# Gated norm of a state-space layer: seam in three parts, root on ScalarE, coefficient off VectorE, second level split

## The edit

- The seam, its gate, the sum with the own terms, the squares and the turns go in three parts of 256, 128 and 128 channels, each with a PSUM bank of its own. A part waits for the units of its own channels only.
- The turns and the four slabs of the projection alternate on TensorE. The six warming multiplications between the turns are gone. The last slab is copied by VectorE, the others by ScalarE.
- The root of the gated norm is a logarithm and an exponential on ScalarE in place of a power on GpSimd; the table with both is loaded ahead of the squares.
- The coefficient is made by ScalarE (product) and GpSimd (sum with D) in place of one instruction of VectorE.
- The three products of the second level are split 2 + 1 around a turn, its gating on VectorE comes one weighing later, and GpSimd adds it in two halves of the channels.

```diff
+        SEAM_PARTS = (slice(0, 2 * P), slice(2 * P, 3 * P), slice(3 * P, 4 * P))
-        SEAM_BANKS = (7, 2)
+        SEAM_BANKS = (7, 2, 6)
-        YZT_BANKS = (5, 0)
+        YZT_BANKS = (5, 5, 0, 4)
...
# TensorE
             def seam(g):
                 pe.wait_ge(past_taps[HALO], len(UNITS) - 2 + g)
-                pe.wait_ge(past_src_ready, past_units(len(UNITS) - 2 + 2 * g))
+                pe.wait_ge(past_src_ready, past_units(len(UNITS) - 2 + g))
...
             past_by_token(7)
-            level(1)
+            level(1, slice(0, 2))
             past_by_token(8)
+            level(1, slice(2, 3))
             past_by_token(9)
+            def yz_turned(g):
+                pe.wait_ge(yz_ready, g + 1)
+                for m in range(SEAM_PARTS[g].start // P, SEAM_PARTS[g].stop // P):
+                    mm = pe.transpose(PS[:, YZT_BANKS[m], m % 2 * P:(m % 2 + 1) * P], yz[:, m * P:(m + 1) * P], ident[:, :])
+                mm.then_inc(yzT_ps, 1)
+
+            def layer_out(m):
+                if m == MZ - 1:
+                    pe.wait_ge(yzT_dve, 1)
+                else:
+                    pe.wait_ge(yzT_sb, 1 if m < 2 else 2)
+                return pe.matmul(PS[:, 3, 0:D], yzT[:, m, :], w_out[:, m, :], start=(m == 0), stop=(m == MZ - 1))
+
             seam(0)
             seam(1)
-            pe.wait_ge(past_taps[HALO], len(UNITS))
-            for i in range(2):
-                keep_warm(WARM_GATE[i])
-                pe.wait_ge(yz_ready, i + 1)
-                for m in range(2 * i, 2 * i + 2):
-                    mm = pe.transpose(PS[:, YZT_BANKS[i], m % 2 * P:(m % 2 + 1) * P], yz[:, m * P:(m + 1) * P], ident[:, :])
-                mm.then_inc(yzT_ps, 1)
+            seam(2)
+            yz_turned(0)
             pe.wait_ge(w_out_ready, MZ)
-            for m in range(MZ):
-                pe.wait_ge(yzT_sb, m // 2 + 1)
-                mm = pe.matmul(PS[:, 3, 0:D], yzT[:, m, :], w_out[:, m, :], start=(m == 0), stop=(m == MZ - 1))
-            mm.then_inc(o1_ps, 1)
+            yz_turned(1)
+            layer_out(0)
+            yz_turned(2)
+            layer_out(1)
+            layer_out(2)
+            layer_out(3).then_inc(o1_ps, 1)
...
# ScalarE
             act.activation(junk[:, :], cb_diag[:, :], ACT.Copy, accum_out=cbd[:, :]).then_inc(diag_sum, 1)
+            act.wait_ge(diag_sum, 1)
+            act.activation(coef[:, :], dt_own[:, 0, :], ACT.Copy, scale=cbd[:, :]).then_inc(coef_ready, 1)
             unit_silu(5)
...
             scale_w_out(3)
+            act.preload_act_table_set("natural_log_exp_and_others")
...
             squares(0)
-            for i in range(2):
-                act.wait_ge(yzT_ps, i + 1)
-                act.activation(yzT[:, 2 * i:2 * i + 2, :], ..., ACT.Copy).then_inc(yzT_sb, 1)
+            act.wait_ge(yzT_ps, 1)
+            act.activation(yzT[:, 0:2, :], ..., ACT.Copy).then_inc(yzT_sb, 1)
             squares(1)
+            act.wait_ge(yzT_ps, 2)
+            act.activation(yzT[:, 2, :], PS[:, YZT_BANKS[2], 0:P], ACT.Copy).then_inc(yzT_sb, 1)
+            squares(2)
+            act.wait_ge(sq_ready, 3)
+            act.wait_ge(ms_ready, 1)
+            act.activation(ms[:, 2:3], ms[:, 2:3], ACT.Ln, bias=ms[:, 3:4]).then_inc(ms_log, 1)
+            act.wait_ge(ms_log, 1)
+            act.activation(rms[:, :], ms[:, 2:3], ACT.Exp, scale=-0.5).then_inc(rms_ready, 1)
...
-            act.preload_act_table_set("natural_log_exp_and_others")
             layer_deviation(ln2, mv2, ve2, rs2, rs2_ready)
...
# GpSimd
             pool.wait_ge(coef_ready, 1)
+            pool.tensor_tensor(coef[:, :], coef[:, :], d_skip[:, :], ALU.add).then_inc(coef_ready, 1)
+            pool.wait_ge(coef_ready, 2)
             pool.tensor_tensor(heads(own_term[:, :]), heads(xs_own[:, :]), over_head(coef[:, :]), ALU.mult)\
...
-            for lv in range(NL - 1):
-                pool.wait_ge(own_sum, lv + 3)
-                pool.wait_ge(term_ready, lv + 2)
-                pool.tensor_tensor(y_own[:, :], y_own[:, :], terms[:, lv, :], ALU.add).then_inc(own_sum, 1)
+            pool.wait_ge(own_sum, 3)
+            pool.wait_ge(term_ready, 2)
+            pool.tensor_tensor(y_own[:, :], y_own[:, :], terms[:, 0, :], ALU.add).then_inc(own_sum, 1)
+            pool.wait_ge(own_sum, 4)
+            pool.wait_ge(term_ready, 3)
+            for half in (slice(0, HID // 2), slice(HID // 2, HID)):
+                pool.tensor_tensor(y_own[:, half], y_own[:, half], terms[:, 1, half], ALU.add).then_inc(own_sum, 1)
...
-            pool.wait_ge(ms_ready, 1)
-            pool.tensor_tensor(rms[:, :], ms[:, 0:1], mhalf[:, 0:1], ALU.pow).then_inc(rms_ready, 1)
...
# VectorE
             unit_conv(6)
-            dve.wait_ge(in_rows, 16)
-            dve.wait_ge(diag_sum, 1)
-            dve.scalar_tensor_tensor(coef[:, :], dt_own[:, 0, :], cbd[:, :], d_skip[:, :], ALU.mult, ALU.add)\
-               .then_inc(coef_ready, 1)
             unit_tap(7, 2)
...
             gated_level(0)
             weigh_past(7)
+            weigh_past(8)
             gated_level(1)
-            weigh_past(8)
             weigh_past(9)
...
-            gate(0)
-            add_own(0)
-            gate(1)
-            add_own(1)
+            for g in range(len(SEAM_PARTS)):
+                gate(g)
+                add_own(g)
             dve.wait_ge(sq_ready, 2)
-            dve.scalar_tensor_tensor(ms[:, 0:1], ms[:, 0:1], EPS, ms[:, 1:2], ALU.add, ALU.add).then_inc(ms_ready, 1)
+            dve.scalar_tensor_tensor(ms[:, 3:4], ms[:, 0:1], EPS, ms[:, 1:2], ALU.add, ALU.add).then_inc(ms_ready, 1)
+            dve.wait_ge(yzT_ps, 3)
+            dve.tensor_copy(yzT[:, 3, :], PS[:, YZT_BANKS[3], P:2 * P]).then_inc(yzT_dve, 1)
```

More of the change, by code:

```diff
@@ L52 @@
 UNIT_BANKS = (6, 7, 2)
-WARM_START, WARM_GATE, WARM_NORM, WARM_MASK, WARM_ROUTE, WARM_VALUES, WARM_HEADS = (11, 2, 2, 2), (2, 1), 7, 2, 6, (1, 4), (1, 2)
+WARM_START, WARM_NORM, WARM_MASK, WARM_ROUTE, WARM_VALUES, WARM_HEADS = (11, 2, 2, 2), 7, 2, 6, (1, 4), (1, 2)
 PAIR_AT = [sum(B - d for d in range(lag)) for lag in range(B)]
@@ L134, in decoder_layer @@
         st, mv, ve, rs, shift = sb("st", B, C, 6), sb("mv", B, C, 2), sb("ve", B, C), sb("rs", B, C), sb("shift", 1)
-        mhalf, eps_col, one_col, before_own = sb("mhalf", C), sb("eps_col", 1), sb("one_col", 1), sb("before_own", P)
+        eps_col, one_col, before_own = sb("eps_col", 1), sb("one_col", 1), sb("before_own", P)
         hT, hT_own = sb("hT", KD, B, L), sb("hT_own", KD, P)
@@ L152, in decoder_layer @@
         y_own, yz_seam, yz, yz_sq, ms, rms = sb("y_own", HID), sb("yz_seam", HID), sb("yz", HID), sb("yz_sq", HID), \
-            sb("ms", 2), sb("rms", 1)
+            sb("ms", 4), sb("rms", 1)
         yzT, x1 = sb("yzT", MZ, P), sb("x1", D)
@@ L196, in decoder_layer @@
             "past_tok_ps seam_ps yz_seam_ready yz_ready sq_ready ms_ready rms_ready")
-        past_src_ready = sem("past_src_ready")
+        past_src_ready, ms_log, yzT_dve = sem("past_src_ready"), sem("ms_log"), sem("yzT_dve")
         yzT_ps, yzT_sb, w_out_ready, o1_ps, x1_ready = sems("yzT_ps yzT_sb w_out_ready o1_ps x1_ready")
@@ L212, in decoder_layer @@
         LEVEL_BANKS = (5, 1, 1)
-        SEAM_BANKS = (7, 2)
-        HALF_HID = HID // 2
+        SEAM_PARTS = (slice(0, 2 * P), slice(2 * P, 3 * P), slice(3 * P, 4 * P))
+        SEAM_BANKS = (7, 2, 6)
         TOK_BANKS = (4, 0)
-        YZT_BANKS = (5, 0)
+        YZT_BANKS = (5, 5, 0, 4)
         X2_BANK, K_BANK, O3_BANK = 3, 2, 7
@@ L440, in past_products_turned, with level @@
                 mm.then_inc(cb_past_ps, 1)
-            def level(lv):
+            def level(lv, slots=slice(None)):
                 pe.wait_ge(cbm_ready, 1)
@@ L449, in level @@
                 mine = SLOTS_OF[lv]
-                for s in mine:
+                for s in mine[slots]:
                     pe.wait_ge(src_ready, s + 1) if s < NS else pe.wait_ge(xsd_ready, 1)
@@ L453, in level @@
                                    start=(s == mine[0]), stop=(s == mine[-1]))
-                mm.then_inc(level_ps, 1)
+                if s == mine[-1]:
+                    mm.then_inc(level_ps, 1)
             def past_by_token(n):
@@ L474, in seam @@
                 pe.wait_ge(past_taps[HALO], len(UNITS) - 2 + g)
-                pe.wait_ge(past_src_ready, past_units(len(UNITS) - 2 + 2 * g))
+                pe.wait_ge(past_src_ready, past_units(len(UNITS) - 2 + g))
+                part = SEAM_PARTS[g]
                 pe.wait_ge(cb_past_sb, C)
@@ L478, in seam @@
                     for b in range(B):
-                        mm = pe.matmul(PS[b * OWN:(b + 1) * OWN, SEAM_BANKS[g], 0:HALF_HID], cb_past[0:ROWS[c], c * B + b, :],
-                                       past_src[0:ROWS[c], b // 2, c, b % 2, g * HALF_HID:(g + 1) * HALF_HID],
+                        mm = pe.matmul(PS[b * OWN:(b + 1) * OWN, SEAM_BANKS[g], 0:part.stop - part.start], cb_past[0:ROWS[c], c * B + b, :],
```

(50 more changed lines are left out.)

## What the kernel has to compute

```python
def _ssm(x, W_in, conv_w, dt_bias, A_log, D, norm_w, W_out):   # x: (4, 256, 256), layer-normalised
    zxbcdt = x @ W_in.T
    z, xBC, dt_raw = ...                       # 512, 768, 64 columns
    xBC = _causal_conv_silu(xBC, conv_w)       # 4 taps
    xs, Bh, Ch = ...                           # 64 heads x 8, state 128
    dt = softplus(dt_raw + dt_bias)
    ...                                        # scan over tokens: Yd (within a chunk) + Yoff (from the past)
    y = (Yd + Yoff) + D[None, None, :, None] * xs
    yz = y * (z * sigmoid(z))
    yn = yz * rsqrt(mean(yz * yz, axis=-1, keepdims=True) + EPS) * norm_w
    return yn @ W_out.T

x = x + _ssm(layernorm(x), ...)
x = x + experts(layernorm(x), ids, ...)
x = x + linear_attention(layernorm(x), ...)
```

## The kernel as it stood

| | |
|---|---|
| Median of 3 runs | 83.48 us (83.15 to 83.51) |
| The profiled execution | 83.56 us |
| Its span, on the slowest core | 81.8 us (cores: 80.3 to 81.8) |
| Busy: TensorE, VectorE, ScalarE, GpSimd | 72.9, 57.4, 43.5, 34.9 us |
| From 40 to 45 us of 5 us: TensorE, VectorE, ScalarE, GpSimd | 5.00, 4.93, 3.19, 4.92 us |
| From 45 to 50 us of 5 us | 4.75, 4.78, 1.03, 3.78 us |
| From 50 to 55 us of 5 us | 4.95, 2.17, 3.15, 2.81 us |
| Granted TensorE clock from 30 to 82 us | 1.00 of full speed |

### Its profile

How to read it: one execution, slowest core, us unless ns; L and a number is a source line. 1 busy time by engine, 2 the same in 40 slices (tenths; PEclk the granted TensorE clock), 3 DMA queues, 4 the chain that set the end, 5 groups by cost and what they waited for, 6 DMA issues and landing times.

```text
span 81.8 us, 1429 instructions; the slowest of 8 cores (80.3 to 81.8 us)
## 1 busy us (share of the span) xinstructions
PE 72.9 (89%) x508; PEld 53.2 (65%) x508; DVE 57.4 (70%) x144; ACT 43.5 (53%) x99; POOL 34.9 (43%) x57
## 2 busy tenths in 40 slices
PE   3977999999999999999999989995999989996660
PEld 3976896494485545635645446883998979975520
DVE  1165899699999976999999997056264365978130
ACT  6024578395669797654278403846125285491710
POOL 2001012298498179999999598800000000500400
PEclk9999999999888999999999999999999999999999
DMA  1958999999972000000000000000000000000001
GB/s 16 262 136 280 297 324 302 320 340 321 346 279 78 0 4 0 0 0 0 0 0 0 0 0 4 8 0 0 0 0 0 0 0 8 0 0 0 0 0 64
DMA packets 3463, 6.93 MB, mean 85 GB/s; under 512 B 512, under 2 KB 1664, under 8 KB 3328
## 3 DMA queue, kind: packets, MB, share of 16 engines
q1 hardware_dynamic: 3456, 6.84, 27.0%
HBM read 6.71 MB, written 0.13 MB: 84 GB/s over the span
## 4 chain that ended last, share of the span: by engine, by line
PE 51%; DVE 27%; ACT 9%; issue 5%; DMA 4%; DVEq 0%; ACTq 0%
DVE xc L969 10%; PE PS L379 7%; PE PS L545 5%; PE PS L358 4%; PE PS L551 4%; PE PS L566 4%; DVE past_src L1021 4%; PE PS L367 4%; DMA x_all<-in_packed 4%; PE PS L348 3%; PE PS L479 3%; PE PS L310 2%; PE PS L320 2%; PE PS L529 2%; PE PS L489 2%
## 5 line engine op out<-in xcount | busy, mean ns | idle before, releaser
L969 DVE SCALAR_TENSOR_TENSOR xc<-PS,small,xc 128x446 f32<-128x446 f32 (+2 forms) x30 | 19.1, 672 | 1.7 <-ACT xc L608 1.3
L348 PE MATMUL PS<-before_own 128*128 128x128 f32 x96 | 14.8, 303 | 1.4 <-DVE before_own L917 1.3
L348 PEld LDWEIGHTS PS<-before_own 128*128 128x128 f32 x96 | 13.7, 216 | 2.1 <-DVE before_own L917 1.3
L379 PE MATMUL PS<-hT,w_x 128*128 128x448 f32 x32 | 14.1, 570 | 0.0
L662 ACT ACTIVATE xc<-xc 128x448 f32<-128x448 f32 x10 | 5.5, 576 | 5.9 <-DVE xc L969 5.9
L379 PEld LDWEIGHTS PS<-hT,w_x 128*128 128x128 f32 x32 | 5.8, 197 | 4.2 <-issue 3.7
L905 POOL TENSOR_TENSOR q_parts<-q_act,small 128x256 f32<-128x256 f32 x1 | 0.6, 618 | 16.7 <-ACT q_act L776 16.7
L608 ACT ACTIVATE xc<-PS,small 128x448 f32<-128x448 f32 x10 | 6.3, 626 | 1.7 <-PE PS L379 1.4
L872 POOL TENSOR_TENSOR src<-xsd,ex_slot 128x512 f32<-128x512 f32 x6 | 6.3, 1077 | 0.0
L809 POOL COPY hT_own<-hT 128x64 f32<-128x64 f32 x4 | 0.9, 236 | 12.0 <-ACT hT L621 12.0
L468 PEld LDWEIGHTS PS<-ident_sb,xc 128*128 128x128 f32 (+1 forms) x32 | 3.5, 134 | 3.2 <-issue 2.7
(11 more groups left out here) (179 smaller groups left out, 142.6 us busy)
## 6 DMA issues: line engine op xcount, KB each, us to landing
x_all<-in_packed SPq DMA_DIRECT2D x4, 256.0 KB, 5.2
experts_w<-in_packed SPq DMA_DIRECT2D x1, 1024.0 KB, 12.2
w_x<-in_packed SPq DMA_DIRECT2D x1, 512.0 KB, 7.1
w_z<-in_packed SPq DMA_DIRECT2D x1, 512.0 KB, 7.5
w_out_sb<-in_packed SPq DMA_DIRECT2D x1, 512.0 KB, 10.4
w_qk<-in_packed SPq DMA_DIRECT2D x1, 512.0 KB, 11.3
cb_m<-in_packed SPq DMA_DIRECT2D x1, 448.0 KB, 8.6
rows<-in_packed SPq DMA_DIRECT2D x1, 288.0 KB, 8.0
```

What stands on the lines that cost most here:

```text
L348: pe.matmul(PS[:, bank, 0:P], before_own[:, :], before_own[:, :], start=True, stop=True)
L379: mm = pe.matmul(unit_psum(n), w_x[:, M_AT[m], kd, :], hT[:, kd, 2 * pair:2 * pair + 2, 0:PAST], start=(kd == 0), stop=(kd == KD - 1))
L969: dve.scalar_tensor_tensor(mine[:, :, tap:], unit_psum(n)[:, :, 0:PAST - tap], conv_w[:, m, HALO - tap:TAPS - tap], mine[:, :, tap:], ALU. ...
```

## Timing with the edit

The kernel now needs 1.0% less time.

The kernel after the change takes 82.62 us (median of 4 runs, 82.44 to 82.78) against 83.45 us before (median of 4): a ratio of 0.9895 with a 95% interval of 0.9859 to 0.9932, so 0.83 us less by the medians and 0.57 to 1.18 us by the interval. It was forecast at 82.9 us, in a range of 82.3 to 83.5. The profiled execution took 82.64 us, its span on the slowest core is 80.9 us (81.8 before).

The account below looks back on a forecast made before the run. The prediction took VectorE and TensorE as both nearly full around the change, the chain of waits passing between them. It summed 0.05 + 0.71 - 0.2 = 0.55 us off 83.45 us, forecasting 82.9 us, between 82.3 and 83.5.

Parts of the forecast that it names:

- First term: Ahead of the gates: taking the coefficient off VectorE mostly makes slack, as TensorE's queue stays as long; 0.05 us gained.
- Second term: Behind the last sum: one turn and three slabs follow instead of two turns and four slabs; 0.22 + 0.49 us less.
- the deduction of 0.2 us: Behind the gates: six gate and add steps replace four and one slab waits for ScalarE's copy; 0.2 us lost.
- Third term: Root of the gated norm: on ScalarE it ends near 52.8 us, just ahead of the projection, and no longer matters.
- The split of the second level: Second level's products and gating: the split and later gating use up slack freed on VectorE; no separate time counted.
- The rival: Seam: 128-channel steps cost 0.49 us like the 256-channel one and await GpSimd's halves; kernel 83.9 us; chance of slower 0.10.

## Review

### Why the time was right and three of its terms were not

**The main cause.** The gain comes from two places. Ahead of the gates, VectorE is freed of the coefficient, and TensorE's last turns no longer wait: the first gate starts 0.29 us earlier, measured from the first product with the keys of the past. Behind the gates, the projection runs between the turns of three parts, and the root is out of its way: from the first gate to the scaling of the projection 4.68 us became 4.31, 0.37 us less. Together the stretch is 0.66 us shorter (16.70 to 16.04; 0.61 to 0.67 by core), of 0.83 us measured (83.45 to 82.62, by the interval 0.57 to 1.18); where the other 0.17 us lie isn't shown. The coefficient alone, moved in the kernel before, gives 0.26 us of the 0.66: the stretch is then 16.44. The kernel after the change with its root put back on GpSimd stands no better (16.45): its projection ends as early, but the scaling waits for the root. With two halves in place of three parts, and both turns ahead of all slabs, it stands at 16.27. So the three parts pay 0.23 us and, as far as these kernels show, only with the root moved.

**The forecast time** of 82.9 us lay 0.28 us above the 82.62 measured; the direction was right. Term by term it was less good. It put 0.05 us ahead of the gates and 0.51 behind them (0.56 together, which it wrote as 0.55), where the traces show 0.29 and 0.37. One term was 0.24 us too small and the other 0.14 too large; that they offset each other is luck.

**First term, the coefficient: forecast 0.05 us, measured 0.29 at the first gate.** The prediction saw that the last four turns wait for a weighing that ends at 47.09 us, but held that TensorE's own queue would end at 47.14 anyway, since half of 1.33 us for eight turns is 0.67. This is the step that failed. The 1.33 us held the wait. With the coefficient alone moved, the eight turns take 1.04 us busy, and on the chain four turns in a full queue take 0.44 us; four that start behind a wait take 0.66, because their first weight load waits too. The second level and this load in the trace before, then the load in the trace after:

```profile
43.90 2.74 PE L452 MATMUL PS<-src,cbm 128*128 128x512 f32 x6
...
47.15 0.40 PEld L468 LDWEIGHTS PS<-ident_sb,xc 128*128 128x128 f32 x4 [0.32 <-DVE past_src L1021]
```

```profile
46.44 0.14 PEld L469 LDWEIGHTS PS<-ident_sb,xc 128*128 128x128 f32 x1 [0.24 <-DVE past_src L1042]
```

In the trace before, the load starts at 47.15 us after 0.32 us of idle, with VectorE as the releaser, and the turns start with it; after the change it starts at 46.44, 0.43 us ahead of the turns (46.87). The second level ended at 46.64 us, so a full queue would have been through with the first four turns at 47.08. By this estimate the wait cost 0.07 us (47.08 to 47.15) and the restart 0.22 us (0.66 less 0.44): 0.29.

The Trainium skill (Perfetto Trace Analysis, section Tensor Engine Instruction) says that the end of a matmul in the profile is estimated, not observed. The trace agrees: four turns show as 0.60 us busy where the chain passes to the next product after 0.44.

**Why the coefficient took 1.18 us for 64 columns.** It has two inputs from SBUF, and GpSimd runs multiplications of 1.08 us each beside it. On all sixteen cores of the two kernels that make it on VectorE it ends 5.29 to 5.32 us behind the start of these multiplications, whether VectorE came to it 4.12 or 4.42 us behind: it took 1.12 to 1.19 us on fifteen cores and 0.89 on one. An instruction of the same form on 128 columns, one of whose inputs lies in PSUM, took 0.33 us in the trace before. So most of its length is a wait for GpSimd. The prediction took it as work. The Trainium skill (SBUF — State Buffer, sections Who interferes with whom and Summary: rules for kernel authors) says that a VectorE instruction with two SBUF inputs contends with a GpSimd instruction that reads SBUF, and that the one that comes second is blocked until the first finishes. The traces agree that VectorE waits, and the first sum below waits too; but that sum, 0.42 us long where GpSimd's addition is through ahead of it, ends 0.27 to 0.28 us behind the addition's end where the two meet, so here VectorE doesn't wait for the whole of it as the profile gives it. Of the 1.18 us, as the core with 0.89 us shows, 0.89 lay in slack and 0.29 were paid at the seam. That the time freed is mostly slack was right; the size of the rest was not.

**Second term, turns and projection: forecast 0.71 us less behind the last sum, less 0.2 for more steps and a slab's wait; measured 0.37 net.** From the end of the last sum to the scaling 2.42 us became 1.99, so 0.43 less. The chain of waits there, before and then after (a slab is two of the products):

```profile
50.65 0.50 DVE yz L1073
51.15 0.04 issue
51.19 0.44 PE PS L524 x2
51.63 1.83 PE PS L529 x8
```

```profile
50.72 0.62 PE PS L531 x2
51.34 0.11 PE PS L522
51.44 1.31 PE PS L531 x6
```

The piece that was mis-sized is the first slab: it waits for ScalarE's copy and stands ahead of the last turn in TensorE's queue. The last part was summed at 50.86 us, but its turn left the queue only behind that slab, which the chain follows to 51.34. This takes 0.48 us, where before the turns followed the sum after 0.05. The six steps of gate and sum took 0.06 us more than the four (2.32 against 2.26). So the deduction of 0.2 us was 0.49 in fact; the turn and the three slabs, 0.11 and 1.31 us against 0.44 and 1.83, saved 0.85 rather than 0.71. With two halves put back the scaling came 0.23 us later, which is what the parts are worth.

**Third term, the root: forecast as no longer on the path, with an end near 52.8 us; it ended at 51.89.** ScalarE does it 0.85 us ahead of the projection's end, so it doesn't set the end in the kernel after the change. But the move carries 0.41 us: with the power back on GpSimd, behind the masks, which the split of the second level makes 0.6 us later than they are without it, the scaling waits for GpSimd. A move that takes nothing off the path before can be what keeps a later step off it.

**The split of the second level: forecast as a use of slack, no cost; it costs 0.19 us of the stretch.** With the level whole again, its gate one weighing earlier and GpSimd's last addition in one piece, the stretch was 15.85 us, the shortest of all; the times, 0.9895 and 0.9898 of the kernel before, don't tell the two kernels apart. Split, GpSimd's last addition runs into VectorE's first sum, which has two SBUF inputs: 0.60 us in place of 0.42. Whether the later gate or the halves bring this about isn't shown, since both were undone together. In kernels with two halves the sign is the other way: with the split, and the root on ScalarE, the scaling came 0.17 us earlier than in the kernel of before with the coefficient moved. There the seam's second half followed the first at once, where without the split it started 0.22 us late, and the first turn behind it came 0.15 us earlier. The root set the end in neither.

**The rival** of the forecast, 128-channel steps as dear as the 256-channel one, and a wait for GpSimd's halves, by which the kernel would have taken 83.9 us, was half there: the steps are cheaper (0.28 and 0.29 us), the wait is real and cost 0.18.

### What to carry to other kernels

A long instruction on a small tile is a question, not a cost: look at what GpSimd does while VectorE seems busy with it, and move one of the two. Where two engines both look full, compare when each would be free: a wait of 0.07 us in a full TensorE queue cost 0.29, since the weight load ahead of the turns started late as well. When work is cut into parts to shorten the way to the end, follow everything that joins at the end, small scalars too, and every engine that is now later.

### What the runs showed of the hardware

- A VectorE instruction of 128x64 with two SBUF inputs took 0.89 to 1.19 us beside GpSimd's multiplications, and its end followed GpSimd's phase, not its own start; one of a single column took 0.68 us beside GpSimd's subtraction, and 0.16 for the same form elsewhere. A 128x256 addition took 0.42 to 0.53 us when GpSimd had gone on to its comparisons, and 0.60 and 0.73 us when GpSimd's addition still ran.
- Four turns of 128 columns in float32 take 0.44 us of a full TensorE queue, and 0.66 us on the chain behind a wait.
- GpSimd's power of one column took 0.57 us; ScalarE's logarithm and exponential of one column took 0.29 and 0.20 us, with the table already there.
